# A graph network's mask transposed by DMA in the last hop instead of by TensorE in the first

### Which function is being tuned?

```python
def cheb_hops(x0, A):              # called with A = adj twice over
    x1 = einsum('bnf,nw->bwf', x0, A)
    x2 = 2.0 * einsum('bnf,nw->bwf', x1, A) - x0
    return [x1, x2]

# layer 0
h = maximum(layernorm(x), 0)
x = x + relu(concat([h] + cheb_hops(h, adj) + cheb_hops(h, adj)) @ Theta1 + bias)
# layer 1
h = maximum(layernorm(x), 0) @ w
e = leaky_relu((h @ a_src)[:, :, None] + (h @ a_dst)[:, None, :], 0.2)
alpha = softmax(where(adj > 0, e, -inf), axis=-1)
x = x + einsum('bij,bjo->bio', alpha, h)
```

### What does the change do?

The mask is no longer made in hop 1 of the first half; the transposes on TensorE, the copies on ScalarE, the stores on GpSimd and the DRAM scratch are gone. VectorE makes the mask of a tile in hop 2 of the second half, when it splits the chunks (that of tile 0 in the last tile of the hop before). SyncE transposes each quarter of it with a DMA from SBUF to SBUF, from `mask` straight into `mt`, which lies where `z` was. For tile 0 the four transposes follow a wait until hop 1 has ended; for tiles 1 to 14 each one stands behind the reload of the same chunk; those of tile 15 stand alone. VectorE overwrites a quarter of `mask` when its transpose has landed, and layer 1's first weights wait for the transposes in place of the loads.

```diff
--- before.py
+++ after.py
...
@@ -88,8 +88,10 @@
             return ctx.enter_context(nc.semaphore(name))
 
 
-        z = sb("z", [P, 2, NT, W], F32R)
-        z_hi, z_lo = z[:, 0], z[:, 1]
+        with nc.sbuf_tensor("z", [P, 2, NT, W], F32R) as z:
+            z_hi, z_lo = z[:, 0], z[:, 1]
+
+        mt = sb("mt", [P, NT, N], BF16)
         a_raw = sb("a_raw", [P, Q, KQ * P])
         a_hi = sb("a_hi", [P, Q, KQ, P], F32R)
         a_lo = sb("a_lo", [P, Q, KQ, P], F32R)
@@ -103,9 +105,7 @@
         ds_keep = sb("ds_keep", [P, 2, HB, NT])
         ds_row = sb("ds_row", [2 * HB * NT, P])
         mask = sb("mask", [P, Q, KQ * P], BF16)
-        mask_t = sb("mask_t", [P, 2, KQ * P], BF16)
         ident = sb("ident", [P, P])
-        ident16 = sb("ident16", [P, P], BF16)
         t_cat = sb("t_cat", [P, 3, D])
         bias_b = sb("bias_b", [P, D])
         w_ext = sb("w_ext", [P, D + 2])
@@ -123,12 +123,10 @@
         PS_Z1 = (4, 6)
         PS_Z0 = (5, 7)
         PS_G = (6, 7)
-        ps_m = [ps[:, 6 + e, 0:KQ * P // 2].bitcast(BF16) for e in range(2)]
 
         g0 = sb("g0", [P, NT, GE])
         s_b = [z_st[:, :, :, :].rearrange("p a e w -> p (a e w)"),
                a_raw[:, :, :].rearrange("p q c -> p (q c)")]
-        mt = z[:, :, :, :].rearrange("p a t w -> p (a t w)").bitcast(BF16).rearrange("p (k n) -> p k n", k=NT)
         dm = sb("dm", [P, 2, 7])
         span = sb("span", [P, 2])
         rq = sb("rq", [P, 2, 2, NT])
...
@@ -259,12 +253,20 @@
 
         @block.sync
         def _(sp):
-            def chunks(n, w):
+            def turn_mask(w, q):
+
+                wait_alone(sp, mask_ready, w * Q + (q + 1), passed)
+                sp.dma_start_transpose(mt[:, w, KQ * P * q:KQ * P * (q + 1)].rearrange("c (k p) -> c k p", k=KQ),
+                                       mask[:, q, :]).then_inc(mask_turned[q], DMA)
+
+            def chunks(n, w, turned=None):
                 for q in range(Q):
 
                     wait_alone(sp, split_ready, n * Q + (q + 1), passed)
                     sp.dma_start(a_raw[:, q, :].rearrange("p (k c) -> p k c", k=KQ),
                                  adj_v[w, :, KQ * q:KQ * (q + 1), :]).then_inc(a_in[q], DMA)
+                    if turned is not None:
+                        turn_mask(turned, q)
 
             def z_tile(half, hop, w, s):
@@ -318,10 +320,19 @@
                         else:
                             wait_alone(sp, h_ready, i * 4 + (2 * s + NT - 1), passed)
                         sp.dma_start(xt[:, s], x_v[1, w]).then_inc(x_in[s], DMA)
+                    opens = isinstance(i, int) and w == 0
                     if not is_last(w, 1):
-                        chunks(tile_no(half, 1, w) + 1, w + 1)
+                        chunks(tile_no(half, 1, w) + 1, w + 1, w if half == 1 and not opens else None)
                     elif half == 0:
                         chunks(tile_no(1, 0, 0), 0)
+                    else:
+                        for q in range(Q):
+                            turn_mask(w, q)
+                    if half == 1 and opens:
+
+                        sp.wait_ge(chunk_used, (tile_no(1, 0, NT - 1) + 2) * Q)
+                        for q in range(Q):
+                            turn_mask(w, q)
                     z_tile(half, 1, w, s)
 
                     if isinstance(i, int) and i == 0:
@@ -331,15 +342,6 @@
                         wait_alone(sp, h_ready, i * 2 + (3 * NT + s + 1) if half else i * 4 + (NT + 2 * s), passed)
                         wait_alone(sp, x1_out[s], i * DMA + half * (NT // 2 * DMA), passed)
                     sp.dma_start(xt[:, 2 + s], x_v[half, w]).then_inc(x_in[2 + s], DMA)
-                    if half == 1:
-                        if isinstance(i, int) and w == 0:
-
-                            sp.wait_ge(chunk_used, (tile_no(1, 0, NT - 1) + 2) * Q)
-                            for mask_stored in mask_out:
-                                sp.wait_ge(mask_stored, NT * Q // 2 * DMA)
-
-                        sp.dma_start(mt[:, w, :], mt_dram[w]).then_inc(mt_first if isinstance(i, int) and i == 0 else mt_in, DMA)
-
 
                 for z_stored in z_out[0] + z_out[1]:
                     sp.wait_ge(z_stored, (half + 1) * (NT // 2 * DMA))
@@ -409,12 +411,6 @@
             with pool.Fori(0, NT // 2) as i:
                 for e in range(2):
                     store_z(0, i * 2 + e, e)
-            with pool.Fori(0, NT) as w:
-                for q in range(Q):
-
-                    pool.wait_ge(mask_copied, w * Q + (q + 3))
-                    pool.dma_start(mt_dram[w, :, KQ * P * q:KQ * P * (q + 1)],
-                                   mask_t[:, q % 2, :]).then_inc(mask_out[q % 2], DMA)
             for half in range(2):
                 def hop2(i, s):
                     w = i * 2 + s
@@ -460,13 +456,6 @@
                 nc.scalar.activation(a_hi[:, q].rearrange("p k c -> p (k c)"), a_raw[:, q, :],
                                      ACT.Copy).then_inc(hi_ready, 1)
 
-            def turned(w, q):
-
-
-                act.wait_ge(mask_turned, w * Q + (q + 1 + Q))
-                wait(act, mask_out[q % 2], w * (Q // 2 * DMA) + q // 2 * DMA)
-                nc.scalar.activation(mask_t[:, q % 2, :], ps_m[q % 2], ACT.Copy).then_inc(mask_copied, 1)
-
             def deviation(v, s):
                 act.wait_ge(var_ready, v + 1)
                 nc.scalar.activation(sd[:, s, :], mv[:, s, :, 1], ACT.Sqrt, bias=eps_t[:, :]).then_inc(sd_ready, 1)
...
@@ -552,8 +541,6 @@
                 def hop1(w):
                     for q in range(Q):
                         high(tile_no(half, 0, w) + 1, q)
-                        if half == 0:
-                            turned(w, q)
 
                 hop1(0)
                 with act.Fori(1, NT) as w:
@@ -630,7 +617,7 @@
                 dve.wait_ge(hi_ready, n * Q + (q + 1))
                 if w is not None:
 
-                    dve.wait_ge(mask_turned, w * Q + (q + 1))
+                    wait(dve, mask_turned[q], w * DMA)
                     nc.vector.tensor_scalar(mask[:, q, :], a_raw[:, q, :], 0.0, None, ALU.is_gt).then_inc(mask_ready, 1)
                 nc.vector.tensor_tensor(a_lo[:, q].rearrange("p k c -> p (k c)"), a_raw[:, q, :],
                                         a_hi[:, q].rearrange("p k c -> p (k c)").bitcast(F32),
...
@@ -835,7 +820,7 @@
                     w = i * 2 + s
 
                     for q in range(Q):
-                        low(tile_no(half, 0, w) + 1, q, w + 1 if half == 0 and not is_last(w, 1) else None)
+                        low(tile_no(half, 0, w) + 1, q, 0 if half == 1 and is_last(w, 1) else None)
                     end_hop1(half, i, s)
 
                 pairs(dve, hop1, 0, NT // 2 - 1)
@@ -847,8 +832,9 @@
                     later, second = (not isinstance(i, int) or w >= k for k in (1, 2))
                     last = half == 1 and is_last(w, 1)
                     sc, sa = ((1 - s) if half else 1), 0
+                    after = w + 1 if half == 1 else None
                     if not last:
-                        low(tile_no(half, 1, w) + 1, 0)
+                        low(tile_no(half, 1, w) + 1, 0, after)
                     if later:
                         norms(job_c(half, w - 1), sc)
                     if half == 0:
@@ -858,19 +844,19 @@
                     if second:
                         evacuate_c(half, w - 2)
                     if not last:
-                        low(tile_no(half, 1, w) + 1, 1)
+                        low(tile_no(half, 1, w) + 1, 1, after)
                     if half == 0:
                         if later:
                             stage_z0(job_a(1, w - 1), 0, 1 - s, i + (NT // 2 + s - 1))
                             low_z(w + (NT - 1), w - 1, 0)
                         norms(job_a(1, w), sa)
                     if not last:
-                        low(tile_no(half, 1, w) + 1, 2)
-                        low(tile_no(half, 1, w) + 1, 3)
+                        low(tile_no(half, 1, w) + 1, 2, after)
+                        low(tile_no(half, 1, w) + 1, 3, after)
                     else:
 
-
-                        dve.wait_ge(mt_first, 2 * DMA)
+                        for turned in mask_turned:
+                            dve.wait_ge(turned, 2 * DMA)
                         dve.wait_ge(chunk_used, tile_no(1, 1, w) * Q + Q + 2)
                         weights(0, 0, 0, range(2))
                     add_z(half, 1, i, s)
@@ -906,7 +892,8 @@
                     low_z(2 * NT - 1, NT - 1, 0)
                 else:
 
-                    dve.wait_ge(mt_in, (NT - 2) * DMA)
+                    for turned in mask_turned:
+                        dve.wait_ge(turned, NT * DMA)
                     weights(0, 0, 0, range(2, NW - 1))
                 evacuate_c(half, NT - 1)
                 if half == 1:
...
@@ -1029,18 +1015,6 @@
                             project_c(job_c(0, NT - 1), 1, shared=False)
```

(41 more changed lines are left out.)

### What did one profiled run look like?

One profiled execution on the slowest core, in us unless ns is written; L12 is line 12 of the kernel. 1 busy time (PEld: TensorE's weight loads), 2 busy tenths in 40 slices (PEclk: granted clock), 3 DMA queues, 4 the chain that ended last, 5 costly groups with the idle time before them and its releaser, 6 DMA issues. The chain is left out here.

```text
span 1372.8 us, 25629 instructions
## 1 busy us (share of the span) xinstructions
PE 1340.7 (98%) x8709; PEld 1191.3 (87%) x8709; DVE 809.2 (59%) x1585; ACT 450.6 (33%) x946; POOL 120.9 (9%) x220
## 2 busy tenths in 40 slices
PE   5899999999999999999999999999999999999997
PEld 5887777788888888888887888899999999999997
DVE  4844444455555554443445455578777777778774
ACT  5843333345554553222225545311110101101011
POOL 1221111101111111000000000010000000000000
PEclk9999999999999999999999999999999999999999
DMA  5565444555556544343556676640312303033001
GB/s 151 179 200 158 150 152 149 158 180 177 191 176 193 189 162 156 115 129 119 179 168 187 213 220 205 194 165 1 124 33 91 118 5 123 13 109 100 22 32 31
DMA packets 233370, 185.99 MB, mean 135 GB/s; under 512 B 10416, under 2 KB 210000, under 8 KB 232304
## 3 DMA queue, kind: packets, MB, share of 16 engines
q1 hardware_dynamic: 217984, 135.88, 33.1%
q0 software_dynamic: 15344, 49.57, 9.7%
HBM read 134.81 MB, written 50.61 MB: 135 GB/s over the span
## 5 line engine op out<-in xcount | busy, mean ns | idle before, releaser
L990 PE MATMUL ps<-g,wt 128*128 128x129 f32 (+1 forms) x4096 | 462.0, 276 | 0.0
L990 PEld LDWEIGHTS ps<-g,wt 128*128 128x128 f32 x4096 | 460.2, 192 | 1.6 <-issue 0.2
L635 DVE TENSOR_TENSOR a_lo<-a_raw,a_hi 128x512 fp32r<-128x512 f32 x256 | 176.2, 690 | 275.6 <-ACT a_hi L460 275.0
L460 ACT ACTIVATE a_hi<-a_raw 128x512 fp32r<-128x512 f32 x256 | 160.6, 630 | 415.8 <-PE ps L977 402.8
L975 PE MATMUL ps<-u,a_hi 128*128 128x512 f32 x512 | 209.0, 408 | 0.8 <-ACT mask_t L468 0.8
L975 PE MATMUL ps<-z,a_hi 128*128 128x512 f32 x512 | 205.1, 400 | 0.0
L977 PE MATMUL ps<-u,a_lo 128*128 128x512 f32 x512 | 202.5, 395 | 0.0
L976 PE MATMUL ps<-u,a_hi 128*128 128x512 f32 x512 | 201.6, 394 | 0.0
L976 PE MATMUL ps<-z,a_hi 128*128 128x512 f32 x512 | 199.6, 390 | 0.0
L977 PE MATMUL ps<-z,a_lo 128*128 128x512 f32 x512 | 199.4, 389 | 0.0
L739 DVE SCALAR_TENSOR_TENSOR wt<-a_raw,rq,z 128x2048 f32<-128x2048 f32 x64 | 149.3, 2348 | 41.4 <-PE ps L990 41.4
(11 more groups left out here) (82 smaller groups left out, 852.8 us busy)
## 6 DMA issues: line engine op xcount, KB each, us to landing
a_raw<-in_adj SPq DMA_DIRECT2D x256, 256.0 KB, 2.8
xt<-in_x SPq DMA_DIRECT2D x64, 256.0 KB, 4.1
z_scratch<-z_st POOLq DMA_DIRECT2D x64, 256.0 KB, 2.6
zin<-z_scratch SPq DMA_DIRECT2D x64, 256.0 KB, 2.8
g_scratch<-g_st POOLq DMA_DIRECT2D x32, 260.0 KB, 2.3
g<-g_scratch SPq DMA_DIRECT2D x8, 1040.0 KB, 6.9
mask_scratch<-mask_t POOLq DMA_DIRECT2D x64, 128.0 KB, 2.4
x_scratch<-xt POOLq DMA_DIRECT2D x32, 256.0 KB, 4.3
```

The lines of the kernel that those rows point to most:

```text
L460: nc.scalar.activation(a_hi[:, q].rearrange("p k c -> p (k c)"), a_raw[:, q, :], ACT.Copy).then_inc(hi_ready, 1)
L635: nc.vector.tensor_tensor(a_lo[:, q].rearrange("p k c -> p (k c)"), a_raw[:, q, :], a_hi[:, q].rearrange("p k c -> p (k c)").bitcast(F32), ...
L990: last = nc.tensor.matmul(ps[:, t // PER, col:col + GC], wt[:, u, P * t:P * (t + 1)], g[e][:, jj * NW + u, 0:GC], start=opens, stop=True, ...
```

### How fast was the old version?

| what | value |
|---|---|
| time, median of 3 | 1372.8 us (1372.32 to 1374.72) |
| profiled execution, its own time | 1374.46 us |
| span of the profile | 1372.8 us |
| TensorE (PE) busy | 1340.7 us, 98% of the span |
| VectorE (DVE) busy | 809.2 us, 59% |
| ScalarE (ACT) busy | 450.6 us, 33% |
| GpSimd (POOL) busy | 120.9 us, 9% |
| granted TensorE clock, mean | 0.996 of full speed |
| DMA | 185.99 MB, mean 135 GB/s |

### Did it help?

Run time went down by 1.8%.

The changed kernel takes 1348.8 us (median; 1348.76 to 1349.64) beside 1373.0 us for the kernel before: a ratio of 0.982, 95% interval 0.9806 to 0.9833, or 24 us less.

What follows compares the result with a forecast made beforehand. TensorE was taken to bound the kernel where the change acts; 64 chunks at 0.31 us give 19.8 us, the added work fits at no cost, so 1372.8 - 19.8 = 1353.0 us, range 1349 to 1385.

Steps and rivals of the forecast that it cites:

- Main cause: Hop 1 of the first half: TensorE bounds it, a chunk taking 3.03 us with mask work against 2.72 us without.
- Size of that term: Hop 1 of the first half: four mask transposes cost 0.31 us per chunk, 19.8 us over 64 chunks, all going.
- end nothing: Hop 1 of the first half: removing ScalarE's 64 copies and GpSimd's 64 stores was to give no further time.
- the list of what the change removes: Hop 1 of the first half: TensorE's transposes, 19.8 us, plus copies and stores counted at nothing; no set-up work named.
- What was added fits: Last hop: 64 transposing transfers of 128 KB fit 1.04 us idle per chunk if they cost about a plain transfer.
- The rival: Last hop: transposes hold engines 2.4 us, overrunning idle time by 1.36 us per chunk; about 1440 us; chance of slower 0.25.
- VectorE is busy for 107 of 200 us: Last hop, 700 to 900 us: VectorE has room for the 64 comparisons moved there; no cost was forecast.

### Why the mechanism was right and the size was not

**Main cause, right.** The measured gain is 24.2 us (1373.0 to 1348.8), and TensorE's transposes account for 18 of it. The prediction said that TensorE bounds hop 1 of the first half and that its mask transposes can be taken off it. With those transposes alone removed from the kernel before, and all other mask work left in, the kernel took 1355.8 instead of 1373.9 us, and the hop shrank from 195.77 to 177.48 us. Of the 25.7 us between the two profiled spans, hop 1 of the first half gave 21.4 and the set-up ahead of it 5.7, and the last hop took back 1.6.

**Size of that term, close.** It was put at 64 x 0.31 = 19.8 us, from the distance of ScalarE's splits with and without mask work. The hop lost 21.44 us: 64 x 0.307 = 19.6 us in the chunks (3.027 us each in place of 2.720), and about 1.8 us at the two ends of the hop, of which 1.5 us are waits of TensorE (0.74 and 0.80 us) that end with ScalarE's copies. The sentence that ScalarE's copies and GpSimd's stores "end nothing" was true of the chunks in between and wrong there: with the transposes gone and the copies left, TensorE still waited 2.4 us at the two ends.

**The step that failed: the list of what the change removes.** The forecast was the time before less 19.8 us of hop 1; everything else that the change takes away was put at nothing. In the set-up two more pieces of VectorE work went away, on the path that sets the end, and hop 1 began 5.70 us earlier (72.05 against 77.75 us): 3.0 us of it lie ahead of TensorE's first transpose, 1.3 in a later wait of TensorE, and 1.3 in a stretch at a lower clock (see Open). The cast of the identity to bf16 made VectorE wait until 9.6 us, while the first tile of x had landed by 3.9 us and the second by 8.0. With that wait put back into the changed kernel, hop 1 began 2.4 us later and the kernel took 1351.4 us in place of 1348.8. The comparisons of tile 0 stood between the split and the next normalisation; with them put back, TensorE's wait there rose from 2.0 to 3.35 us, hop 1 began 1.7 us later and the kernel took 1350.9 us. Both pieces go in hunks that the diff above does not show, and the page of the profile before shows only that TensorE was busy for 5 tenths of its first slice: which waits those were had to be read from the timeline.

**What was added fits, nearly.** The prediction compared the transposing transfers with the engines' idle time, 1.04 us per chunk. They landed in 2.8 us, and a plain transfer of the same bytes in 2.4 us. Beside plain transfers they raised the DMA share from 0.67 to 0.80, which is 0.13 x 12.7 us per tile of four chunks, or, as an estimate, about 0.4 us of the engines per chunk. The rival, engines held for 2.4 us per transpose and a kernel of about 1440 us, did not come about: with plain transfers in their place the hop took 202.72 us again and the kernel 1348.9 us. The Trainium skill, Advanced Engine Details and Errata, section X-Bar Transpose (TRN2), calls transposing transfers as fast as regular ones. The trace agrees for what this kernel feels, but not in the share of the engines, the landing or the issue, 1.19 against 0.50 us.

**What the last hop gave back, 1.56 us, was not forecast.** That VectorE is busy for 107 of 200 us, so that the comparisons fit, is an average. In the tiles in which VectorE also prepares layer 1, the comparisons stand ahead of the normalisation, ScalarE writes h later, and TensorE waits 1.05 us where it had waited 0.20, and 0.46 us two tiles later, where it had not waited. With the comparisons cut to 8 columns, 1.06 us of the hop came back; the kernel's time did not show it (1350.7 against 1350.9 us). The rest, about 0.5 us, is open.

**Open.** About 1.3 of the 5.70 us belong to a stretch of the projections in which TensorE had a lower clock. From the end of its wait, two rounds of transposes and 24 matmuls took 10.05 us before and 8.74 us after. The granted clock was 0.50 over 40 to 46 us before, which is its lower level (1.2 GHz), and 0.72 over 35 to 41 us after, a mix of the two levels. The wait ahead of it was longer before (3.34 against 2.01 us), but the run with the comparisons put back, where it was 3.35 us, kept 0.72 over its own 36 to 42 us, and so did the run with the identity's wait put back (37.5 to 43.5 us). With only the transposes taken from the kernel before, and so with all of its set-up, the clock was 0.50 over 38.7 to 44.7 us. So the longer slow stretch showed in both kernels with the set-up of before and in no other, and neither piece alone brings it back. Both together were not tried, and what ends the stretch is not shown.

### What carries over to other kernels?

When a change removes a unit of work, follow each thing that existed only for it (constants, casts, first-tile copies) back to the start of the program: in the set-up, where TensorE has nothing else to do yet, a cast of 0.23 us cost 1.5 to 2.6 us by the wait that stood with it. A share of busy time says that moved work fits on average; whether it stands ahead of something that TensorE waits for is read from the order of the instructions in the tightest tile. In this kernel a transposing transfer, with a tile's time (12.7 us) to land and 2.8 us needed, took the transposes off a bound TensorE at almost their full price.

### What did the runs show of the hardware?

A transposing DMA of 128 x 512 bf16 from SBUF to SBUF took 1.19 us of issue on SyncE, against 0.50 us for a plain one, and landed in 2.8 against 2.4 us (medians of 64). The packets under 512 B of the whole run were 43,952 with it and 10,160 with plain transfers in its place, or 528 more per transpose. GpSimd's affine_select of 128 x 128 began 8.2 to 9.3 us after the memset that it follows in the seven traces, with no wait on any engine in the profile, so that the identity matrix was there at 9.6 to 10.7 us.
